# The 176 inner features of an expert grouped as 128 + 48 for the down products, with the 48 twice on the partitions

**Profile.** One profiled execution on the slowest core, in us unless ns is written; L12 is line 12 of the kernel. 1 busy time (PEld: TensorE's weight loads), 2 busy tenths in 40 slices (PEclk: granted clock), 3 DMA queues, 4 the chain that ended last, 5 costly groups with the idle time before them and its releaser, 6 DMA issues.

```text
span 457.1 us, 9101 instructions
## 1 busy us (share of the span) xinstructions
PE 407.4 (89%) x2545; PEld 362.8 (79%) x2545; DVE 293.3 (64%) x1041; ACT 268.7 (59%) x759; POOL 302.8 (66%) x247
## 2 busy tenths in 40 slices
PE   4798799999989998999999999999989999999500
PEld 3596688899979897989989888878879899999500
DVE  3577686456875768765776735669879566666226
ACT  3456657677768765677577751733776555665300
POOL 1485677848566659778798963655468677777713
PEclk9999999999999999999999999999999999999855
DMA  7592079999950001000001341365696778877584
GB/s 246 205 326 76 1 248 349 336 339 340 339 170 25 1 24 37 18 21 28 25 14 39 105 132 53 101 211 147 185 253 126 127 130 131 131 131 107 62 243 135
DMA packets 55448, 65.30 MB, mean 143 GB/s; under 512 B 3560, under 2 KB 48744, under 8 KB 55400
## 3 DMA queue, kind: packets, MB, share of 16 engines
q1 hardware_dynamic: 47096, 54.04, 38.9%
q0 software_dynamic: 8304, 10.69, 14.6%
HBM read 29.09 MB, written 35.62 MB: 142 GB/s over the span
## 4 chain that ended last, share of the span: by engine, by line
PE 54%; DVE 13%; ACT 9%; issue 8%; DMA 7%; POOL 5%; SPq 1%; POOLq 0%; ACTq 0%; DVEq 0%
PE bank L685 7%; PE bank L651 7%; PE bank L588 6%; PE bank L709 6%; PE bank L492 5%; DMA sums<-out_of,ids 5%; PE bank L662 5%; PE bank L557 3%; ACT probs L974 3%; PE bank L531 2%; PE bank L546 2%; PE bank L571 2%; ACT work L954 2%; ACT probs L972 2%; PE bank L697 2%
## 5 line engine op out<-in xcount | busy, mean ns | idle before, releaser
L1727 POOL DMA_INDIRECT sums<-out_of,ids x47 | 77.7, 1653 | 28.6 <-ACT out_of L1116 16.4
L1692 POOL TENSOR_TENSOR probs<-probs,rsum 128x768 f32<-128x768 f32 x32 | 47.1, 1471 | 43.2 <-DVE rsum L1254 43.1
L588 PE MATMUL bank<-wo,oT 128*128 128x256 f32 x256 | 60.8, 380 | 0.0
L685 PE MATMUL bank<-w_all,xT 128*128 x282 | 56.9, 337 | 1.8 <-DVE xT L1449 0.7
L1670 POOL TENSOR_TENSOR work<-work,sinT 128x512 f32<-128x512 f32 x32 | 43.0, 1344 | 13.3 <-DVE w_all L1220 5.3
L588 PEld LDWEIGHTS bank<-wo,oT 128*128 128x128 f32 x256 | 46.6, 190 | 5.5
L492 PE MATMUL bank<-hT,wq 128*128 128x256 f32 x360 | 49.9, 288 | 0.2 <-DVE work L1228 0.2
L685 PEld LDWEIGHTS bank<-w_all,xT 128*128 128x128 f32 x282 | 44.3, 188 | 4.1 <-issue 3.7
L492 PEld LDWEIGHTS bank<-hT,wq 128*128 128x128 f32 x360 | 45.2, 191 | 1.5 <-issue 0.7
L709 PE MATMUL bank<-w_all,aT 88*128 x282 | 45.2, 296 | 0.0
L1675 POOL TENSOR_TENSOR qT<-work 128x512 f32<-128x512 f32 x32 | 43.5, 1360 | 2.5
(11 more groups left out here) (199 smaller groups left out, 964.0 us busy)
## 6 DMA issues: line engine op xcount, KB each, us to landing
x_rows<-blank SPq DMA_DIRECT2D x4, 4968.0 KB, 36.8
x_of_tile<-x_rows SPq DMA_DIRECT2D x47, 138.0 KB, 2.6
raw<-gate_up_dram SPq DMA_DIRECT2D x10, 512.0 KB
sums<-blank SPq DMA_DIRECT2D x3, 1152.0 KB, 8.0
summed<-sums SPq DMA_DIRECT2D x12, 256.0 KB, 5.4
raw<-down_dram SPq DMA_DIRECT2D x8, 352.0 KB
raw<-wq_dram SPq DMA_DIRECT2D x4, 512.0 KB
wo<-wo_dram SPq DMA_DIRECT2D x4, 512.0 KB, 8.4
```

The costliest lines, as they stand in the source:

```text
L588: mm = nc.tensor.matmul(y_ps[:, t, :], oT[:, j, t * P:(t + 1) * P], wo[:, 2 * p + j, :], start=(p == 0 and j == 0 and t == 0), stop=(p == ...
L685: mm = nc.tensor.matmul(gu_ps[t % 2], xT[:, t % 2, xsel, kc, :], w_gu[:, e, ws, kc, :, :].rearrange("p e g n -> p (e g) n"), start=(k == 0 ...
L1692: nc.gpsimd.tensor_tensor(e, e, by, ALU.mult).then_inc(norm_ok, 1)
L1727: nc.gpsimd.indirect_dma_start(sums_d[t % SUMS][:, :], bass.IndirectOffsetOnAxis(ids[:, t % IDS:t % IDS + 1], 0), out_of[:, t % 4, :], Non ...
```

**Timings so far.**

| | us |
|---|---|
| time, median of 3 runs (lowest to highest) | 459.25 (458.51 to 459.56) |
| profiled execution, its own time | 458.9 |
| its span | 457.1 |
| TensorE busy | 407.4 |
| VectorE busy | 293.3 |
| ScalarE busy | 268.7 |
| GpSimd busy | 302.8 |

**Computes.**

```python
# E = 16 experts, H = 256, inner features I = 176; x: (1024, 256)
routing_weights = softmax(x @ gate_w.T)
topk_w, topk_ids = top_k(routing_weights, 4)
for e in range(E):                       # w13_e: (352, 256), w2_e: (256, 176)
    coef = sum(where(topk_ids == e, topk_w, 0), axis=-1)
    g, u = split(x @ w13_e.T)            # 176 features each
    acc += ((silu(g) * u) @ w2_e.T) * coef[:, None]
out = shared + acc
x = x + gb * out
```

**Change tried.** The 176 inner features are grouped as 128 + 48 in place of 88 + 88. The first group has its three passes as before. The 48 features of the second group stand twice on the partitions, at 0 to 47 and at 64 to 111, in the activations and in the weights. The activations hold the hi part at 0 to 47, zeros between, and the lo part at 64 to 111; the hi weights stand in both places. One product over 112 partitions is then hi x hi and lo x hi at once, and a product over 48 partitions is hi x lo, so that five products do for six. For this the down weights are loaded by three transfers in place of one (128 rows, and 48 rows twice, of two experts), the product with the coefficient is two VectorE instructions for one, the lo part of the activations is two for one, and silu of the even tiles is kept in the buffer of the attention mask.

```diff
--- before.py
+++ after.py
@@ -41,7 +41,8 @@
 AT_COEF = HID
 AT_TOKEN = HID + EXPERTS
 GU = 2 * INNER
-HALF_INNER = INNER // 2
+LAST_INNER = INNER - P
+LAST_ROWS = P // 2 + LAST_INNER
 W_GU = 2 * KC * GU
 W_DN = 2 * 2 * HID
 W_EXPERT = W_GU + W_DN
@@ -165,9 +166,8 @@
 
         with ExitStack() as scope:
             w_all = at(scope, "w_all", [P, EXPERTS, W_EXPERT], F32R)
-            act_of = at(scope, "act_of", [P, 2, INNER], F32)
-            silu_even = at(scope, "silu_even", [P, INNER], F32)
-            at(scope, "above_act_of", [P, BELOW_SHARED + 2048 + 8192 + 4096 - EXPERTS * W_EXPERT - 3 * INNER], F32)
+            act_of = at(scope, "act_of", [P, 2, 2, P], F32)
+            at(scope, "above_act_of", [P, BELOW_SHARED + 2048 + 8192 + 4096 - EXPERTS * W_EXPERT - 4 * P], F32)
             out_of = at(scope, "out_of", [P, 4, HID], F32)
             xT = at(scope, "xT", [P, 2, 2, KC, P], F32R)
             with ExitStack() as inner:
@@ -176,7 +176,7 @@
             aT = at(scope, "aT", [P, 2, 2, 2, P], F32R)
             x_of_tile = at(scope, "x_of_tile", [P, X_RING, ROW], F32)
             one_of = at(scope, "one_of", [P, TILES, EXPERTS], BF16)
-            silu_of_tile = [silu_even, at(scope, "silu_odd", [P, INNER], F32)]
+            silu_of_tile = [mask[:, 0:INNER], at(scope, "silu_odd", [P, INNER], F32)]
 
         with ExitStack() as scope:
             summed = at(scope, "summed", [P, SUMS, BATCH, NT, HID], F32)
@@ -290,7 +290,7 @@
 
             kind, first, *n = expert_piece(i)
             if kind == "dn":
-                return [(w_dn[0:HALF_INNER, first:first + 2].rearrange("p e s k n -> p s e k n"), dn_piece(i))]
+                return [(w_dn[:, first:first + 2].rearrange("p e s k n -> p s e k n"), dn_piece(i))]
             return [(w_gu[:, e, :, :, :, off:off + m], gu_piece(i)[:, c, :, :, col:col + m]) for e, off, c, col, m in gu_parts(first, n[0])]
 
         def parts_in_unit(b, p, first_unit):
@@ -339,8 +339,11 @@
         def raw_piece(i):
             return raw[:, i % RAW, :].rearrange("p (c n) -> p c n", c=splits[i][2])
 
+        def loads_of(i):
+            return 3 if i >= FIRST_AT and not SHARED_AT <= i < EXPERTS_AT and expert_piece(i)[0] == "dn" else 1
+
         def raw_landed(i):
-            return 16 * (i // RAW + 1)
+            return 16 * sum(loads_of(j) for j in range(i % RAW, i + 1, RAW))
 
         def norm1(b):
             return 0 if b == 0 else 2 * b - 1
@@ -355,7 +358,7 @@
             return raw[:, i % RAW, :].rearrange("p (c k g n) -> p c k g n", k=KC, g=2, n=P)
 
         def dn_piece(i):
-            return raw[0:HALF_INNER, i % RAW, :].rearrange("p (e k n) -> p e k n", e=2, k=2)
+            return raw[:, i % RAW, :].rearrange("p (k e n) -> p e k n", e=2, k=2)
 
 
         def stats2(b):
@@ -413,8 +416,10 @@
                 wait_split(sp, i - RAW)
                 kind, first, *n = expert_piece(i)
                 if kind == "dn":
-                    sp.dma_start(raw[0:HALF_INNER, i % RAW, :].rearrange("r (k n) -> r k n", n=HID),
-                                 down_rows[first * INNER:(first + 2) * INNER, :].rearrange("(k r) n -> r k n", r=HALF_INNER)).then_inc(raw_in[i % RAW], 16)
+                    rows = down_rows[first * INNER:(first + 2) * INNER, :].rearrange("(e r) n -> r e n", r=INNER)
+                    sp.dma_start(dn_piece(i)[:, :, 0, :], rows[0:P]).then_inc(raw_in[i % RAW], 16)
+                    for at in (0, P // 2):
+                        sp.dma_start(dn_piece(i)[at:at + LAST_INNER, :, 1, :], rows[P:INNER]).then_inc(raw_in[i % RAW], 16)
                 else:
                     sp.dma_start(raw[:, i % RAW, 0:n[0] * 512].rearrange("p (c n) -> p c n", n=512),
                                  up_d[first:first + n[0]].rearrange("c p n -> p c n")).then_inc(raw_in[i % RAW], 16)
@@ -694,7 +699,7 @@
                 else:
                     pe.wait_ge(fin_ok, 2)
                 for k in range(2):
-                    tr = nc.tensor.transpose(at_ps[t % 2][0:HALF_INNER, k, :], act_of[:, t % 2, k * HALF_INNER:(k + 1) * HALF_INNER], ident[:, :])
+                    tr = nc.tensor.transpose(at_ps[t % 2][:, k, :], act_of[:, t % 2, k, :], ident[:, :])
                 tr.then_inc(at_ok, 1)
 
             def expert_down(t, e):
@@ -703,12 +708,11 @@
                     pe.wait_ge(out_of_ok, t - 1)
                 else:
                     pe.wait_ge(fin_ok, 3 + t)
-                n = 0
-                for k in range(2):
-                    for as_, ws in PASSES:
-                        mm = nc.tensor.matmul(yt_ps[t % 2], aT[0:HALF_INNER, t % 2, as_, k, :], w_dn[0:HALF_INNER, e, ws, k, :].rearrange("p e n -> p (e n)"),
-                                              start=(n == 0), stop=(n == 5))
-                        n += 1
+                whole, rest = slice(0, P), slice(0, LAST_ROWS)
+                for n, (rows, as_, ws, k) in enumerate(((whole, 1, 0, 0), (whole, 0, 1, 0), (slice(0, LAST_INNER), 0, 1, 1),
+                                                        (rest, 0, 0, 1), (whole, 0, 0, 0))):
+                    mm = nc.tensor.matmul(yt_ps[t % 2], aT[rows, t % 2, as_, k, :], w_dn[rows, e, ws, k, :].rearrange("p e n -> p (e n)"),
+                                          start=(n == 0), stop=(n == 4))
                 mm.then_inc(yt_ok, 1)
 
             def modulation(part, fields, at_row):
@@ -930,7 +934,7 @@
                         act.wait_ge(down_ok, STEPS)
                     kind, first, *n = expert_piece(i)
                     if kind == "dn":
-                        to = nc.scalar.activation(w_dn[0:HALF_INNER, first:first + 2, 0], dn_piece(i), ACT.Copy)
+                        to = nc.scalar.activation(w_dn[:, first:first + 2, 0], dn_piece(i), ACT.Copy)
                     else:
                         for e, off, c, col, m in gu_parts(first, n[0]):
                             to = nc.scalar.activation(w_gu[:, e, 0, :, :, off:off + m], gu_piece(i)[:, c, :, :, col:col + m], ACT.Copy)
@@ -1105,7 +1109,7 @@
                 act.wait_ge(at_ok, t + 1)
                 if t >= 2:
                     act.wait_ge(yt_ok, t - 1)
-                nc.scalar.activation(aT[0:HALF_INNER, t % 2, 0], at_ps[t % 2][0:HALF_INNER], ACT.Copy).then_inc(at_hi, 1)
+                nc.scalar.activation(aT[:, t % 2, 0], at_ps[t % 2], ACT.Copy).then_inc(at_hi, 1)
 
             def expert_out(t):
                 act.wait_ge(yt_ok, t + 1)
@@ -1206,7 +1210,7 @@
                 else:
                     kind, first, *n = expert_piece(i)
                     if kind == "dn":
-                        at = w_dn[0:HALF_INNER, first:first + 2]
+                        at = w_dn[:, first:first + 2]
                         to = nc.vector.tensor_tensor(at[:, :, 1], dn_piece(i), at[:, :, 0].bitcast(F32), ALU.subtract)
                     else:
                         for e, off, c, col, m in gu_parts(first, n[0]):
@@ -1453,12 +1457,20 @@
                 dve.wait_ge(x_read, t + 1)
                 if t >= 2:
                     dve.wait_ge(at_ok, t - 1)
-                nc.vector.scalar_tensor_tensor(act_of[:, t % 2, :], silu_of_tile[t % 2][:, :], csel[:, t % 4:t % 4 + 1], gu_ps[t % 2][:, 1, :],
-                                               ALU.mult, ALU.mult).then_inc(act_ok, 1)
+                halves = act_of[:, :, 1, :].rearrange("p s (k n) -> p s k n", k=2)
+                if t == 0:
+                    nc.vector.memset(halves[:, :, :, LAST_INNER:], 0.0)
+                silu, up, by = silu_of_tile[t % 2], gu_ps[t % 2][:, 1, :], csel[:, t % 4:t % 4 + 1]
+                nc.vector.scalar_tensor_tensor(act_of[:, t % 2, 0, :], silu[:, 0:P], by, up[:, 0:P], ALU.mult, ALU.mult)
+                twice = [P, 2, LAST_INNER]
+                nc.vector.scalar_tensor_tensor(halves[:, t % 2, :, 0:LAST_INNER], silu[:, P:INNER].unsqueeze(1).to_broadcast(twice), by,
+                                               up[:, P:INNER].unsqueeze(1).to_broadcast(twice), ALU.mult, ALU.mult).then_inc(act_ok, 1)
 
             def act_of_rest(t):
                 dve.wait_ge(at_hi, t + 1)
-                nc.vector.tensor_tensor(aT[0:HALF_INNER, t % 2, 1], at_ps[t % 2][0:HALF_INNER], aT[0:HALF_INNER, t % 2, 0].bitcast(F32), ALU.subtract).then_inc(at_lo, 1)
+                half = slice(P // 2, P)
+                nc.vector.tensor_tensor(aT[:, t % 2, 1, 0], at_ps[t % 2][:, 0, :], aT[:, t % 2, 0, 0].bitcast(F32), ALU.subtract)
+                nc.vector.tensor_tensor(aT[half, t % 2, 0, 1], at_ps[t % 2][half, 1, :], aT[half, t % 2, 0, 1].bitcast(F32), ALU.subtract).then_inc(at_lo, 1)
 
             nc.vector.memset(ones[:, :], 1.0)
             nc.vector.memset(probs20[:, :, EXPERTS:EXPERTS + 4], SENTINEL)
```

**Effect.** The kernel now needs 2.6% more time.

| | us |
|---|---|
| before, median of 6 runs in the same session | 457.97 (455.87 to 459.56) |
| after, median of 6 runs | 471.02 (469.41 to 471.16) |
| ratio, with its 95% interval | 1.0256 (1.0222 to 1.029) |
| span of the profiled execution, after | 468.2 (457.1 before) |

A forecast was written before the change was run, and what follows sets the result against it. The prediction took TensorE alone to bound the loop from 357.6 us, and accumulating stores before that. Down products -4.0 us and added loads +1.3 us gave -2.7 us, thus 456.5 us, between 454.3 and 460.0.

The forecast's parts named there:

- the price of the down products: Down products in the expert-tile loop: six take 0.72 us, 0.12 us each; one product less saves 0.12 us per period.
- the sum: Whole kernel: -4.0 us from the down products plus 1.3 us for the loads, -2.7 us in all, thus 456.5 us.
- The saving of 4.0 us in 34 periods: Loop from 357.6 to 429.6 us, on TensorE alone: one product less in each period, 34 x 0.12 = 4.0 us back.
- VectorE's added work: Expert-tile loop: two more VectorE instructions per tile, 0.3 us more on 1.32 us, 1.6 of 2.0 us, so hidden.
- lose 1.3 us to the loads: Loop before 357.6 us, on accumulating stores: 384 KB more down weights for four expert pairs, 1.3 us lost, partly hidden.
- The strongest way to the other side: Loop: stores don't follow a 2.0 us period, almost no gain; loads lengthen the start 2 us: 461 us; slower overall 0.16.

**Why the prediction was wrong.**

**The direction, and the step that failed.** The forecast was 456.5 us, 2.7 below 459.25, with 454.3 to 460.0 as its range; 471.02 was measured, 13.1 us above the 457.97 of the runs of before beside it. The step that failed was the price of the down products. Six products over 88 rows took 0.72 us, 0.12 each, and the sum took the new ones, over 128, 48 and 112 rows, to cost 0.12 as well. They cost 0.98 us for five. The saving of 4.0 us in 34 periods became a loss of 34 x (2.39 - 2.12) = 9.2 us.

**The main cause.** Where a product over 48 rows comes between products over 128 and 112 rows, TensorE holds back two weight loads, that of the 48 and that of the one behind it, which otherwise run under the product ahead. With that one product run over 112 rows, and everything else of the change in place, the five products took 0.60 us and the kernel 460.94 us, 10 of the 13 us back. So the two cost 0.98 - 0.60 = 0.38 us in every tile, 0.19 us each. The idle time before the two loads is 0.26 us of it (3.7 and 3.9 us in 29 tiles); where the other 0.12 lies is open. With one of the six products of the kernel before cut to 48 of its 88 rows, and nothing else changed, it took 470.97 us, 13.4 more than before. With two neighbouring products cut, the six took 1.10 us for 0.72 and a round 2.51 us, the same as with one: the going over costs, not the product. The change with 64 rows for 48 took 468.87 us, its two loads idle for 3.8 and 4.1 us in 30 tiles. Where products over 88 or over 112 rows have none but products over 128 beside them, nothing is held: the idle time before their loads is 0.0 us.

The Trainium skill, page "TensorEngine Tiling (Array Packing)", sections "Available Configurations" and "Key Properties", lists the array with 128 rows or in row tiles of 64 or 32, and says that "Changing tiling mode (not just tile) drains the TensorE". If a product over up to 64 rows is run in a smaller row tile, the rule makes going to it and back a change of mode. The trace fits this: 48 and 64 rows behave alike and 88, 112 and 128 alike, and the weight loads at each boundary are idle beforehand (3.7 and 3.9 us in 29 tiles). That the compiler chose a smaller row tile for these products is argued from this and was not read from the instructions.

**What held of the sum.** One product over 88 rows less, in the kernel before, shortened the period from 2.12 to 1.99 us and gave 454.51 us for 457.55: 0.12 us was right as the price of such a product. That its loop became 3.9 us shorter, near the 4.0 of the sum, is in part luck. The 30 rounds from the 14th tile's down products to the 44th's gave 2.0 us and not 3.6, since some waited for an accumulating store (one round took 2.97 us), and 1.7 us came in the rounds ahead, from which the sum took no saving.

**VectorE and the loads were under-priced.** VectorE's added work was put at 0.3 us per tile. After the change VectorE is busy for 14.60 us of 20; at a period of 2.39 us these are 8.4 tiles, so 1.74 us each for 1.32, that is 0.4 more. That was to stay hidden, and in the part bounded by TensorE it mostly does. In the first rounds of the loop, where VectorE also makes the lo parts of the expert weights, it doesn't. There the chain was to stand on the accumulating stores, as before, and to lose 1.3 us to the loads; it moved to VectorE, and no run shows the 1.3 us by themselves. The chain of waits of the kernel after (xT is the lo part of x, act_of the product with the coefficient, aT the lo part of the activations, w_all the split of expert weights):

```profile
329.22 0.42 DVE xT L1453
329.64 0.26 DVE act_of L1464
329.90 0.23 DVE act_of L1466
330.12 0.20 DVE aT L1472
330.34 0.29 DVE aT L1473
330.63 0.03 issue
330.66 1.36 DVE w_all L1217 x3
```

VectorE is busy for 18.95 of the 20 us from 320 to 340 and goes from one instruction to the next with 0.03 us between; of the 11.5 us that the loop grew, 11.5 - 9.2 = 2.3 us fall outside those 34 rounds, so in the first ones, where this chain stands: the 13th tile's down products come 37.5 us into the loop, and 35.2 in the kernel before. Set against five products alone in the kernel before (454.51 us, loop 101.9 us), the change with that product over 112 rows took 460.94 us and 106.5 us of loop. Splitting VectorE's two instructions alone, with five products, brought the loop to 103.4 us, so 1.5 of these 4.6 us. Of the other 3.1 us, the timelines give some 1.4 to VectorE's instruction on partitions 64 to 127, behind which instructions start late: in the first rounds, where VectorE never pauses in either kernel, the same work took 3.00 us (333.39 to 336.39) with that instruction and 2.63 us (327.19 to 329.82) without it, and the fifth tile's down products started 16.0 and 14.6 us into the loop. How the 1.7 us left divide between this and the added loads, no run told apart.

**The strongest way to the other side** was named as the accumulating stores not following a shorter period, at 461 us. That wasn't it: the period grew, and the share of the DMA engines fell from 79% to 75%. There is something in it, though, at a period of 2.0 us: with five products alone in the kernel before, one round of 2.47 us and one of 2.97 came behind stores of 4.99 and 5.42 us. As it happens, 460.94 us is what the change takes once the products over 48 rows are mended, for other reasons. So the idea of five products for six, even without its main fault, gives no gain here: the ratio on record to before is 1.0036 (0.9992 to 1.008).

**What to carry to other kernels.**

A product over fewer rows is not a cheaper one, and may be a dearer one: where a chain of pipelined products mixes 48 or 64 rows with 88 or more, price each crossing (0.19 us here, more than a product of 256 columns at 0.12), keep such products together, or pad them, with zeros or with terms that do no harm, to a number of rows that goes with their neighbours, as the 112 rows did (88, 112 and 128 went together here; nothing between 64 and 88 was run). In the trace, look at the idle time before the weight loads by shape, not at TensorE's busy share, which was 20 of 20 us from 360 to 380 us before and after. When one engine's work is cut by adding instructions to another, look at that other engine in the stage where it is fullest, not at its mean.

**What the runs showed of the hardware that was not expected.**

- One product over 48 rows among products over 88 to 128 cost two times 0.19 us per round, the weight loads at its two sides standing idle beforehand; 64 rows did the same. None was held between 88, 112 and 128 rows (idle time 0.0 us before 68 loads over 112 rows and 168 over 88).
- A VectorE instruction whose operands start at partition 64 doesn't overlap with its neighbours that start at partition 0. The change with its product over 48 rows run over 112 has three such late starts per tile, of about 0.1 us each: that of the lo part of the activations on partitions 64 to 127, that of the copy of the token numbers behind it, and that of the lo part of x, three instructions after the copy and the first to read PSUM at partition 0 again. The instructions between the last two start before the one ahead has ended. The Trainium skill, page "VectorE: DVE Perf Modes", section "Two Vector instructions with no wait between them", has a model for this: an instruction is held until every earlier one has finished if an input starts in another quadrant of 32 partitions than the last read of that memory, or its output in another than the last write to it. The three late starts of the timeline are those that the model names: the lo part on partitions 64 to 127 by its reads and its write, the copy by its read and its write, and the lo part of x by its read of PSUM.
